# Inverse degrees earlier in layer one, and a reordered set-up, in a three-layer graph network

### What does this kernel compute?

```python
def _sage_conv(x, src, dst, Wl, bl, Wr):
    agg = jax.ops.segment_sum(x[src], dst, num_segments=x.shape[0])
    deg = jax.ops.segment_sum(jnp.ones_like(dst, dtype=x.dtype), dst, num_segments=x.shape[0])
    mean = agg / jnp.maximum(deg, 1.0)[:, None]
    return mean @ Wl + bl + x @ Wr
...
h = jnp.maximum(_layernorm(x, axis=-1), 0.0)      # x: 12500 x 128
h = _sage_conv(h, src, dst, Wl0, bl0, Wr0)        # to 256
h = jax.nn.relu(_batchnorm(h, g0, b0))
h = _sage_conv(h, src, dst, Wl1, bl1, Wr1)        # 256 to 256
h = jax.nn.relu(_batchnorm(h, g1, b1))
x = x + _sage_conv(h, src, dst, Wl2, bl2, Wr2)    # to 128
```

### What was edited?

Four parts. (1) The three row vectors that TensorE turns into columns get two signals in place of one: VectorE goes on after the first (`bound_row`), and copies the other two, which now stand in another bank, after it has formed the step tiles. (2) The statistics of the second group stand ahead of `starts_of_steps`, and at each group border the scales stand ahead of the clear. (3) The two stores of the set-up are issued for pairs of chunks, and the transposed store follows two chunks behind in place of six. (4) The inverse degrees are computed in the 17th dense turn of layer one, stored at once, and loaded to all partitions as soon as the last dense unit is used, ahead of the layer's own input; the branch for unsorted edges makes its own.

```diff
@@ -332,7 +332,7 @@
-        s_h0_out = [sem(f"s_h0_out{u}") for u in range(DEPTH)]
+        s_h0_out = [sem(f"s_h0_out{w}") for w in range(DEPTH // 2)]
...
@@ -599,26 +602,26 @@
             sp.dma_start(x_nat[0:LAST_ROWS, BLOCKS - 1, :], x[(BLOCKS - 1) * P:NODES, :]).then_inc(s_x[GROUPS - 1], 16)
 
             tb0 = table[0].rearrange("(b p) f -> p b f", p=P)
-            T_LAG = DEPTH - 2
-
-            def store_h0T(n, u):
-                sp.wait_ge(s_h0ev, n + 1)
-                sp.dma_start(input_dram[0][ds(n, 1)].rearrange("a p c -> p (a c)"), h0T_stage[:, u, :]).then_inc(s_slot[u], 16)
-
-            def store_h0(n, u, t):
-                sp.wait_ge(s_h0, (n + 1) * 2)
-                sp.dma_start(tb0[:, ds(n * 2, 2), :],
-                             h0_stage[:, u, :].rearrange("p (j f) -> p j f", j=2)).then_inc(s_h0_out[u], 16)
+            T_LAG = 2
+            pairs = (CHUNKS + 1) // 2
+
+            def store_h0T(n, u, count):
+                sp.wait_ge(s_h0ev, n + count)
+                sp.dma_start(input_dram[0][ds(n, count)].rearrange("a p c -> p a c"), h0T_stage[:, u:u + count, :]).then_inc(s_slot[u // 2], 16)
+
+            def store_h0(n, u, t, count):
+                sp.wait_ge(s_h0, (n + count) * 2)
+                sp.dma_start(tb0[:, ds(n * 2, 2 * count), :],
+                             h0_stage[:, u:u + count, :].rearrange("p a (j f) -> p (a j) f", j=2)).then_inc(s_h0_out[u // 2], 16)
                 if not isinstance(n, int) or n >= T_LAG:
-                    store_h0T(n - T_LAG, (u - T_LAG) % DEPTH)
-            each_chunk(sp, store_h0)
-            for u in range(DEPTH):
-                sp.wait_ge(s_h0_out[u], 16 * uses(CHUNKS, u, DEPTH))
+                    store_h0T(n - T_LAG, (u - T_LAG) % DEPTH, 2)
+            each_pair(sp, store_h0)
+            for w in range(DEPTH // 2):
+                sp.wait_ge(s_h0_out[w], 16 * uses(pairs, w, DEPTH // 2))
             sp.sem_inc(s_tables, 1)
-            for n in range(CHUNKS - T_LAG, CHUNKS):
-                store_h0T(n, n % DEPTH)
-            for u in range(DEPTH):
-                sp.wait_ge(s_slot[u], 16 * uses(CHUNKS, u, DEPTH))
+            store_h0T(CHUNKS - 1, (CHUNKS - 1) % DEPTH, 1)
+            for w in range(DEPTH // 2):
+                sp.wait_ge(s_slot[w], 16 * uses(pairs, w, DEPTH // 2))
 
             def store_counts(pair, half):
                 sp.wait_ge(s_count_ev, pair * (2 * QUADS_HB) + 2 * QUADS_HB)
...
@@ -652,7 +655,19 @@
             with sp.Fori(1, UNIT_TURNS) as turn:
                 load_first(turn)
             load_first(UNIT_TURNS)
+            def load_inverse(landed):
+                for g in range(GROUPS):
+                    first, end = (CH * n for n in group(g))
+                    sp.dma_start(inverse[:, first:end],
+                                 inverse_dram[first:end].rearrange("(a n) -> a n", a=1).to_broadcast([P, end - first])
+                                 ).then_inc(landed[g], 16)
+
+            by_block = inverse_dram.rearrange("(b n) -> b n", n=P)
+            sp.wait_ge(s_inv, 1)
+            sp.dma_start(by_block, degrees[0:BLOCKS, :]).then_inc(s_inv_out, 16)
             sp.wait_ge(s_unit_used, UNITS)
+            sp.wait_ge(s_inv_out, 16)
+            load_inverse(s_inv_all)
 
             with if_irregular(sp):
                 sp.wait_ge(s_degree, 1)
...
@@ -679,23 +694,15 @@
                 sp.wait_ge(s_row_made, 32)
                 sp.dma_start(node_row[0:1, :], node_dram.rearrange("(a n) -> a n", a=1)).then_inc(s_node_row, 16)
                 sp.wait_ge(s_new_edges, 2)
-
-            def load_inverse():
-                for g in range(GROUPS):
-                    first, end = (CH * n for n in group(g))
-                    sp.dma_start(inverse[:, first:end],
-                                 inverse_dram[first:end].rearrange("(a n) -> a n", a=1).to_broadcast([P, end - first])
-                                 ).then_inc(s_inv_all[g], 16)
+                sp.wait_ge(s_new_inv, 1)
+                sp.dma_start(by_block, degrees[0:BLOCKS, :]).then_inc(s_new_inv_out, 16)
+                sp.wait_ge(s_new_inv_out, 16)
+                load_inverse([s_new_inv_all] * GROUPS)
 
             for g in range(GROUPS):
                 first, end = group(g)
                 sp.dma_start(big[:, 0, first * CH:end * CH].rearrange("p (n c) -> p n c", c=CH),
                              input_dram[0][first:end].rearrange("n p c -> p n c")).then_inc(s_h0T_back[g], 16)
-            sp.wait_ge(s_inv, 1)
-            sp.dma_start(inverse_dram.rearrange("(b n) -> b n", n=P), degrees[0:BLOCKS, :]).then_inc(s_inv_out, 16)
-            sp.wait_ge(s_inv_out, 16)
-            load_inverse()
-
             body_rows = (BLOCKS - 1) * P
 
             def stores(layer, staged, rows_staged):
...
@@ -920,7 +927,7 @@
 
             def normalise(n, u, t):
                 wait(act, s_h0T, n - (DEPTH - 1))
-                wait(act, s_h0_out[u], t * 16)
+                wait(act, s_h0_out[u // 2], t * 16)
                 blocks, biases, scales = (a[:, ds(n * 2, 2)] for a in (x_nat, nbias, rstd))
                 for j in range(2):
                     nc.scalar.activation(h0_stage[:, u, j * P:(j + 1) * P], blocks[:, j, :], ACT.Relu,
...
@@ -1035,11 +1042,12 @@
         def _(pe):
             pe.wait_ge(s_const, CONSTS)
             pe.wait_ge(s_step_rows, STEP_CONSTS)
-            for k, row in enumerate((bound_row, away_row, grain_row)):
+            for k, row in ((0, bound_row), (1, away_row), (3, grain_row)):
                 for c in range(NCH):
-                    last = nc.tensor.matmul(ps[:, 0, k * NCH + c:k * NCH + c + 1], row[:, c * P:(c + 1) * P], ones[0:1, 0:1],
+                    last = nc.tensor.matmul(ps[:, k % 2, k * NCH + c:k * NCH + c + 1], row[:, c * P:(c + 1) * P], ones[0:1, 0:1],
                                             start=True, stop=True)
-            last.then_inc(s_stepT, 1)
+                if k != 1:
+                    last.then_inc(s_stepT, 1)
             pe.wait_ge(s_natf, 1)
             pe.wait_ge(s_steps_kept, 1)
             for k, nat in enumerate((src_f, rel_f)):
...
@@ -1259,7 +1267,7 @@
             pe.wait_ge(s_dense, dense_kept(1))
 
             def own_1(n, u, t):
-                pe.wait_ge(s_slot[u], t * 16 + (16 + 16 * uses(CHUNKS, u, DEPTH)))
+                pe.wait_ge(s_slot[u], t * 16 + (16 + (16 * uses((CHUNKS + 1) // 2, u, DEPTH // 2) if u < DEPTH // 2 else 0)))
                 wait(pe, s_z1, (n - (DEPTH - 1)) * 2)
                 for m in range(2):
                     for k in range(2):
...
@@ -1326,8 +1334,7 @@
             def tiles_of_steps():
 
                 dve.wait_ge(s_stepT, 1)
-                link(V.tensor_copy(step_cols[:, :, :].rearrange("p k c -> p (k c)"), ps[:, 0, 0:3 * NCH]))
-                dve.sem_inc(s_steps_kept, 1)
+                link(V.tensor_copy(bounds, ps[:, 0, 0:NCH]))
                 dve.wait_ge(s_first_row, 16)
                 for c in range(NCH):
                     ins = V.tensor_scalar(under[:, c, :], first_row, bounds[:, c:c + 1], 0.0, ALU.is_lt, ALU.add, accum_out=step_tile[:, c:c + 1])
...
@@ -1335,6 +1342,10 @@
                 link(V.tensor_scalar(step_tile[:, :], step_tile[:, :], 1.0, 0.0, ALU.subtract, ALU.max))
                 link(V.tensor_copy(step_idx[:, 0, :], step_tile[:, :]))
                 dve.sem_inc(s_step_made, 1)
+                dve.wait_ge(s_stepT, 2)
+                V.tensor_copy(away, ps[:, 1, NCH:2 * NCH])
+                link(V.tensor_copy(grains, ps[:, 1, 3 * NCH:4 * NCH]))
+                dve.sem_inc(s_steps_kept, 1)
 
             def starts_of_steps():
 
...
@@ -1375,7 +1386,7 @@
             steps_ps = flat_ps[:, 4 * 512:4 * 512 + STEP_PAD]
 
             def keep_steps(k):
-                dve.wait_ge(s_stepT, k + 2)
+                dve.wait_ge(s_stepT, k + 3)
                 if k == 0:
                     link(V.tensor_copy(low_all, twice(steps_ps)))
                 else:
...
@@ -1419,7 +1430,7 @@
 
             def keep_h0T(n, u, t):
                 dve.wait_ge(s_h0T, n + 1)
-                wait(dve, s_slot[u], t * 16)
+                wait(dve, s_slot[u // 2], t * 16)
                 V.tensor_copy(h0T_stage[:, u, :], ps[:, u, 0:CH]).then_inc(s_h0ev, 1)
 
             tiles_of_steps()
...
@@ -1428,8 +1439,8 @@
             for k, to in enumerate((idx_all[:, :], rel_all[:, :])):
                 dve.wait_ge(s_edgeT, k + 1)
                 V.tensor_copy(to, flat_ps[:, k % 2 * 2048:k % 2 * 2048 + STEPS]).then_inc(s_edges, 1)
+            norm_stats(1)
             starts_of_steps()
-            norm_stats(1)
 
             def clear(g):
                 first, end = group(g)
...
@@ -1438,8 +1449,8 @@
 
             def next_norm(g):
                 if g:
+                    norm_scales(g)
                     clear(g - 1)
-                    norm_scales(g)
                 if 0 < g < GROUPS - 1:
                     norm_stats(g + 1)
```

(20 more changed lines are left out.)

### What did one profiled run look like?

One profiled execution on the slowest core, in us unless ns is written; L12 is line 12 of the kernel. 1 busy time (PEld: TensorE's weight loads), 2 busy tenths in 40 slices (PEclk: granted clock), 3 DMA queues, 4 the chain that ended last, 5 costly groups with the idle time before them and its releaser, 6 DMA issues. The chain is left out here.

```text
span 3867.7 us, 66240 instructions
## 1 busy us (share of the span) xinstructions
PE 3327.7 (86%) x19058; PEld 2233.9 (58%) x19058; DVE 1881.6 (49%) x5253; ACT 719.4 (19%) x1438; POOL 2584.6 (67%) x2650
## 2 busy tenths in 40 slices
PE   2257878776999979899999999999787999999996
PEld 2146763333555557766666666666776555555553
DVE  6677767776878745333333233233264333333333
ACT  1204557884000005200000000000003000000002
POOL 4476777665777740377667677677771777777777
PEclk8567556887999989889889898889589999999996
DMA  5514556677777761866566666555546998888864
GB/s 119 149 50 148 186 185 248 246 272 233 208 201 205 195 211 44 294 184 182 168 179 183 170 182 181 174 174 151 171 140 226 276 246 237 235 238 235 222 183 160
DMA packets 770132, 743.90 MB, mean 192 GB/s; under 512 B 57319, under 2 KB 689017, under 8 KB 764522
## 3 DMA queue, kind: packets, MB, share of 16 engines
q1 hardware_dynamic: 672216, 521.86, 45.0%
q0 software_dynamic: 92832, 219.11, 19.6%
q10 hardware_dynamic: 4978, 1.59, 0.2%
HBM read 568.91 MB, written 173.44 MB: 192 GB/s over the span
## 5 line engine op out<-in xcount | busy, mean ns | idle before, releaser
L825 POOL DMA_INDIRECT ring<-table,idx_now x2416 | 2378.5, 984 | 949.5 <-issue 699.6
L1477 DVE TENSOR_TENSOR big<-big,ps 128x32 f32 (+1 forms) x2416 | 484.2, 200 | 1622.6 <-PE ps L1073 1211.0
L1073 PE MATMUL ps<-onehot,ring 128*128 128x32 f32 x6592 | 925.4, 298 | 226.7 <-DMA ring<-table,idx_now 103.5
L1117 PE MATMUL ps<-area 128*128 128x512 f16 (+2 forms) x5018 | 1081.2, 373 | 0.3 <-ACT big L1000 0.3
L1073 PEld LDWEIGHTS ps<-onehot,ring 128*128 128x128 f32 x6592 | 910.6, 219 | 284.3 <-issue 232.9
L1117 PEld LDWEIGHTS ps<-area 128*128 128x128 bf16 x5018 | 524.2, 108 | 488.1 <-issue 114.5
L936 ACT ACTIVATE idx_now<-idx_all 128x5 int32 (+3 forms) x516 | 106.0, 207 | 2595.9 <-PE ps L1073 2578.2
L1089 PE MATMUL ps<-area 128*128 128x392 f16 (+2 forms) x1808 | 382.7, 372 | 122.9 <-ACT big L950 75.4
L950 ACT ACTIVATE big<-ps 128x784 f16<-128x784 f32 x544 | 420.0, 821 | 132.6 <-PE ps L1089 127.5
L1576 DVE TENSOR_TENSOR area<-ps,area 128x1024 f16<-128x1024 f16 x454 | 392.7, 920 | 42.0 <-PE ps L1089 39.8
L1089 PEld LDWEIGHTS ps<-area 128*128 128x128 f16 x1808 | 182.1, 135 | 298.7 <-ACT big L950 177.8
(11 more groups left out here) (154 smaller groups left out, 1936.2 us busy)
## 6 DMA issues: line engine op xcount, KB each, us to landing
edge_count<-big SPq DMA_DIRECT2D x34, 3136.0 KB
area<-edge_count SPq DMA_DIRECT2D x98, 1088.0 KB, 6.7
area<-edge_count SPq DMA_DIRECT2D x98, 640.0 KB, 5.2
big<-edge_count SPq DMA_DIRECT2D x32, 1280.0 KB
ring<-table,idx_now POOLq DMA_INDIRECT x2416
area<-table SPq DMA_DIRECT2D x98, 256.0 KB, 3.3
ring<-input SPq DMA_DIRECT2D x98, 256.0 KB, 2.7
input<-ring SPq DMA_DIRECT2D x48, 512.0 KB, 3.9
```

Source lines behind the costliest of these rows:

```text
L825: pool.indirect_dma_start(out=ring[:, g * n + j, 0:width], out_offset=None, in_=table[layer][:, :], in_offset=bass.IndirectOffsetOnAxis(ap ...
L1073: last = nc.tensor.matmul(to[:, m * W:(m + 1) * W], ring[:, k, m * P:(m + 1) * P], onehot[:, k, :], start=True, stop=True)
L1117: last = nc.tensor.matmul(dense_ps(layer, f, b_)[:, 0:wide].rearrange("p (h c) -> p h c", c=PAIR), plane[:, of:of + P], counts[:, at // PA ...
L1477: V.tensor_tensor(sums, sums, step, ALU.add).then_inc(s_acc[layer], 1)
```

### How long did it take before?

| | before |
|---|---|
| median of 3 runs | 3867.7 us (3865.38 to 3869.25) |
| profiled execution, own time | 3869.5 us |
| profiled execution, span | 3867.7 us |
| TensorE busy | 3327.7 us (86%) |
| GpSimd busy | 2584.6 us (67%) |
| VectorE busy | 1881.6 us (49%) |
| ScalarE busy | 719.4 us (19%) |
| DMA, mean over the span | 192 GB/s |
| mean granted clock | 0.849 |

### Did it help?

The kernel now needs 1.0% less time.

| | before | changed |
|---|---|---|
| median | 3868.47 us (3865.38 to 3876.25, 4 runs) | 3826.89 us (3824.52 to 3829.47, 4 runs) |
| ratio, 95% interval | | 0.9895 (0.9878 to 0.9912) |
| profiled execution, own time | 3869.5 us | 3824.52 us |
| profiled execution, span | 3867.7 us | 3822.6 us |
| mean granted clock | 0.849 | 0.857 |

The kernel became 41.6 us faster (3868.47 - 3826.89). The busy times hardly moved: VectorE 1878.6 us, GpSimd 2583.9 us. The two profiled spans differ by 45.1 us, somewhat more than the medians.

The account below looks back on a forecast made before the run. The prediction took two serial stretches as the bound, the set-up and the turn from layer one's edge sums to its dense product: 3867.7 - 38 - 6 = 3824 us, range 3811 to 3841 us.

Parts of the forecast that it names:

- the early inverse degrees: End of layer one: TensorE's 3.20 us idle and about 3 us of slow products go, some lost again; 6 us together.
- The signal after 30 of 90 products: Set-up: VectorE, signalled after the first 30 TensorE products, starts the step tiles about 13.2 us sooner.
- Statistics in VectorE's idle time: Set-up: second statistics, about 8 us with small operations, fill VectorE's 7.87 us wait for gathered rows.
- The stretch from the first copy to the first gather: Set-up: from the first copy near 86 us to a table at about 136 to 140 us.
- The scales ahead of the clears: Set-up, two group borders: ScalarE restarts 3.5 us sooner at each, about 7 us.
- The stores in pairs: Set-up: half the store issues go, and slots freed earlier stop holding VectorE back; no separate size.
- the DMA rate as the limit: Set-up stores: 12.8 MB at about 300 GB/s at most take 43 us, less what is stored before.
- The working of the table's time: Set-up: 43 us of stores from 86 us on; table at about 136 to 140 us, not 176.06 us.
- some of it lost again: End of layer one: the layer's input loads behind the inverse degrees, losing part of the gain; no separate size.
- The strongest way to the other side: Set-up stays paced by stores and gathers; 6.4 MB of inverse degrees delay last gathers: about 3877 us; slower 0.03.
- 38 + 6 = 44 us: Whole kernel: 38 us from the set-up and 6 us from the end of layer one, off 3867.7 us.

Follow-up runs that it names:

- the old order: The changed kernel with the second statistics behind the starts of the steps and the scales behind the clears again: 3839.73 us against 3873.21 us, ratio 0.9912.

### Why was the prediction right?

- **The main cause** is the set-up. The first table of layer one is complete, and its first gather issued, at 139.66 us in place of 176.06 us: 36.4 us, and everything behind it moves along. With the set-up's three parts alone the kernel took 3827.71 us against 3864.94 us (ratio 0.9898, 0.9871 to 0.9925), as with the whole change (0.9895); with the early inverse degrees alone it took 3864.51 us against 3864.94 us (1.0002, 0.9989 to 1.0015).
- **The signal after 30 of 90 products.** VectorE waited for all 90 before it formed the step tiles; signalled after the first 30, it was forecast to gain 13.2 us, whole on the path. It did: with one signal after all of them again, the first copy came 12.7 us and the first gather 13.0 us later.
- **Statistics in VectorE's idle time.** Made while VectorE waited for gathered rows, the second group's statistics were forecast to gain 8 us. With them behind that wait again the first copy came 7.9 us later. Together these two gave 20.9 us up to the first copy, against 21 us forecast.
- **The stretch from the first copy to the first gather** shrank by 15.5 us (68.91 to 53.36) where about 17 us were forecast, but its shares were mis-sized. The scales ahead of the clears were given 7 us; with them put back behind the clears the stretch grew by 3.1 us only (to 56.5 us). The stores in pairs were given no price of their own; with single stores, and the transposed store six chunks behind again, it grew by 9.8 us (to 63.2 us). The remaining 2 to 3 us are not assigned.
- **What paces the stores.** The forecast took the DMA rate as the limit, 300 GB/s at most. In the kernel before it was not the limit: SyncE issued a store of 128 KB about every 0.62 us, so the 256 KB of a chunk took 1.25 us, 210 GB/s, and twice, for 7.1 and 6.1 us, it issued nothing while ScalarE waited for its scales. With stores of 256 KB the DMA engines filled up, at 331 GB/s, except in one pause of 9.63 us in which VectorE cleared and made statistics instead of copies. This pause is the largest gap left in the stretch, and neither the forecast nor an experiment priced it. The Trainium skill, in "DMA: Bandwidth & Descriptors", section "Rules for kernel authors", advises to coalesce many small transfers into a large one; by that rule the trace agrees, 206 GB/s with stores of 128 KB and 331 GB/s with stores of 256 KB. Its section "Issuing engines are not separate DMA queues" calls the time to initiate a DMA "usually small relative to the DMA itself"; here it was not, since the stores came 0.62 us apart while 128 KB at the 331 GB/s reached later would take about 0.40 us (an estimate).
- **The working of the table's time does not add up.** The forecast put 43 us of stores behind a first copy at 86 us, less what is stored before. That gives 129 us or less, not the 136 to 140 us that it states, and no term fills the difference. The table came at 139.66 us, 53.36 us behind the first copy, since the stretch moved 14.2 MB, the gathers of step edges among them, which is 47 us at 300 GB/s, and it paused. That the stated time fits is in so far luck.
- **The early inverse degrees** are the term that was wrong: forecast 6 us, measured about 1 us by the traces, and none that the time alone can show. What was to be won was there: without TensorE's gap the product stage takes 86.5 to 87.7 us in the six kernels with the early loads, against 93.3 and 91.6 us in the two without, 5.4 us less on the mean. The loss was named in the forecast as "some of it lost again", and under-sized: 12.8 MB of loads now run ahead of and beside the last gathers in place of 6.4 MB, and from the last dense product to the first weight product it is 29.4 to 31.7 us in five kernels in place of 25.9 and 26.0 us, 4.3 us more on the mean. Of these, 3.5 us lie before the last addition. With the inverse degrees just as early but only the first group's 4.2 MB loaded ahead, the stretch to the first weight product was 25.35 us and the product stage 86.5 us, so it is the loads in front that took most of the gain back, and not the early computation. Another reading, that GpSimd's gathers stood further behind, is excluded by the same traces: GpSimd had 9 to 12 gathers still to start when the last dense product ended; between kernels with equally many the loads in front cost 3.5 to 4.2 us.
- **The strongest way to the other side** was a set-up that stays paced by its stores and gathers, while the loads in front delay the last gathers. The first half did not happen: the 30 gathers of step edges began at 86.5 us and the last was issued at 122.7 us, ahead of the table. The second half happened, with 3.5 us up to the last addition.
- **The sum.** 38 + 6 = 44 us forecast, 41.6 us measured. The traces show 36.4 us and 1 us. The rest of the profiled difference of 45.1 us lies mostly in the bodies between the first code cast and the last dense product, 1182.0 us before and 1173.1 us after; that stretch took anything from 1173 to 1182 us in eight kernels, with no order by the parts they had, so it is not put down to the change. Where it comes from stays open. That the total came within 3 us of the forecast is therefore partly luck: most of the 5 us that were not gained at the end of layer one was made up by a difference that was not forecast. For the same reason the totals of single parts (0.9942 with single stores, 0.9921 with one signal, 0.9912 with the old order) do not rank them; the time of the first gather does: 9.9, 13.0 and 11.0 us later.

### What carries over to other kernels?

A DMA share well under one beside a queue that issues at an even interval points to a queue bound by its issuing: here larger stores raised the rate, and VectorE's waits for slots fell from 23.4 us to 12.0 us. An average over the stretch hides its pauses; look for stores that stop altogether, and for the engine whose work they wait for. When a load is moved earlier to close a gap, count what is in flight at its new place: send ahead only the part that the first consumer needs. In a set-up with several serial chains, signal each product when it is ready, and place work that needs nothing in the waits of the engine that is on the path.

### What did the runs show of the hardware?

- Removing 3.2 us of idle time from TensorE saved 5.4 us of the product stage on the mean of the traces, more than the gap itself: the granted clock was lower in and behind the gap, and TensorE's busy time for the same 392 products was 90.09 us with the gap and 86.97 us without it. In the kernel before:

```profile
1430.00:1435.00 5.00, 4.52 (x21) 3.65 (x19) 0.00 (x0) 0.00 (x0) 0.00 (x0) 0.99 0.75 311
1435.00:1440.00 5.00, 2.28 (x5) 1.85 (x6) 1.43 (x4) 0.11 (x1) 0.00 (x0) 0.69 0.99 423
1440.00:1445.00 5.00, 5.00 (x16) 4.09 (x15) 1.96 (x6) 1.57 (x4) 0.00 (x0) 0.62 0.86 363
1445.00:1450.00 5.00, 5.00 (x25) 4.41 (x24) 2.71 (x9) 2.52 (x6) 0.00 (x0) 1.00 0.44 188
```

  TensorE is granted 0.99 of full speed (2.4 GHz) from 1430 to 1435 us, idles 3.20 us, and is granted 0.69 and 0.62 in the next two stretches, between the levels of 2.4 and 1.2 GHz, before it is back at 1.00. With the early inverse degrees it stayed at the upper level once there (0.98 to 1.00). The Trainium skill describes two levels of this clock, 1.2 and 2.4 GHz, in "TensorE: Matmul & The Clock Gate", section "Part 1: The HAM clock gate (the "warmup" mystery)". The trace agrees: the same four products took 2.07 us just behind the gap (at 1437.72 us before) and 1.03 us in the changed kernel (at 1393.82 us), a factor of two.
- SyncE's stores of 128 KB followed one another at about 0.62 us though the DMA engines were far from full (share 0.66); with stores of 256 KB the rate reached 331 GB/s.
- Layer one's last gathers are sensitive to bulk loads beside them: with 12.8 MB of loads issued there, the last addition came 3.5 us later on the mean than with 6.4 MB (25.1, 25.2, 23.9, 25.5 and 25.6 us behind the last dense product in five kernels, 21.5 and 21.7 us in two); with only 4.2 MB issued ahead it came at 21.5 us. The gathers still to start were 9 to 12, and between kernels with equally many the difference was 3.5 to 4.2 us.
- Between the last evacuation and the first weight product TensorE was idle for 1.5 and 1.9 us in the two kernels with 6.4 MB of loads issued, for 1.6 to 3.4 us in the five with 12.8 MB, and for 1.2 us with 4.2 MB ahead. In the five the profile puts the end of this wait on VectorE's signal that the sums are done, which stands behind the branch for unsorted edges; what holds VectorE there no run shows.
